# Attention with normalized keys: the squares of the keys on ScalarE, and the sums and the fold of the norms later in the step

## The diff under test

ScalarE computes the squares from PSUM right behind its copy of the key piece, and GpSimd's squares are gone. The projection of the next piece now waits for both, and ScalarE's square waits until the sum two pieces before has freed its buffer. The sums of pieces 2 and 3 move from parts 6 and 0 to parts 0 and 1 of the next step, and the fold, the mean squares, the power and the turn of the norms each move one part later (FOLD_AT = 1).

```diff
--- before.py
+++ after.py
@@ -392,7 +392,9 @@
 
     KEY_AT = {1: 0, 3: 1, 4: 2, 5: 3}
     VALUE_AT = [{0: 0, 2: 1, 4: 2, 6: 3}, {0: 4, 2: 5, 4: 6}]
-    SUM_AT = {3: 0, 5: 1, 6: 2}
+
+    SUM_AT = {3: (2, 0), 5: (2, 1), 0: (1, 2), 1: (1, 3)}
+    FOLD_AT = 1
 
     SLOTS_OF = [1 + max(i for i, s in enumerate(SLOTS) if TILES[s[0]][0] < z) for _, z in CHUNKS]
 
@@ -663,15 +665,6 @@
                 pool.wait_ge(q_hi_ready, at(b, h, 0, 1, 1))
                 pool.tensor_tensor(q_lo[:, h], q_raw[:, h], q_hi[:, h], ALU.subtract).then_inc(q_lo_ready, 1)
 
-            def squares(b, h, g):
-
-                a, z = CHUNKS[g]
-                pool.wait_ge(kT_raw_ready, at(b, h, 2, NC, g + 1))
-
-                wait_from(pool, k_summed, at(b, h, 2, NC, g - 1))
-                pool.tensor_tensor(k_sq[:, g % 2, 0:z - a], kT_raw[:, g % 2, 0:z - a], kT_raw[:, g % 2, 0:z - a],
-                                   ALU.mult).then_inc(k_squared, 1)
-
             def split_keys(b, h, g):
 
                 a, z = CHUNKS[g]
@@ -692,10 +685,9 @@
                     for hh in range(KH):
                         split_queries(0, hh)
                 for j in range(NS):
-                    if norm and j == 1:
+                    if norm and j == FOLD_AT + 1:
                         inverse_norms(b, h)
                     if project and j in KEY_AT:
-                        squares(b, h, KEY_AT[j])
                         split_keys(b, h, KEY_AT[j])
                     if project and j in KEY_AT and next_context(b, h):
                         split_context(b + 1, KEY_AT[j])
@@ -737,9 +729,11 @@
                 a, z = CHUNKS[g]
                 act.wait_ge(kT_ready, at(b, h, 2, NC, g + 1))
 
-                wait_from(act, k_squared, at(b, h, 2, NC, g - 1))
                 wait_from(act, kT_lo_ready, at(b, h, 2, NC, g - 1))
                 act.activation(kT_raw[:, g % 2, 0:z - a], kT_ps[:, 0:z - a], ACT.Copy).then_inc(kT_raw_ready, 1)
+
+                wait_from(act, k_summed, at(b, h, 2, NC, g - 1))
+                act.activation(k_sq[:, g % 2, 0:z - a], kT_ps[:, 0:z - a], ACT.Square).then_inc(k_squared, 1)
 
             def values_hi(b, h, i):
 
@@ -885,17 +879,17 @@
                         output(b, h)
                     if scores and j in SCORES:
                         scale_scores(b, h, *SCORES[j][0])
-                    if norm and j == 0:
-                        sum_squares(b, h, 1, NC - 1)
+                    if j in SUM_AT and SUM_AT[j][0] == 1 and norm:
+                        sum_squares(b, h, *SUM_AT[j])
                     if project and j in KEY_AT:
                         keys_hi(b, h, KEY_AT[j])
                     if project and j in VALUE_AT[h % 2]:
                         values_lo(b, h, VALUE_AT[h % 2][j])
-                    if norm and j == 2:
+                    if norm and j == FOLD_AT + 2:
                         turn_norms(b, h)
                     if scores and j in SCORES:
                         scale_scores(b, h, *SCORES[j][1])
-                    if norm and j == 0:
+                    if norm and j == FOLD_AT:
                         mean_squares(b, h)
                     if scores and j in COMPLETE:
 
@@ -908,8 +902,8 @@
                         dve.tensor_scalar(shift[:, q:q + 1], row_max[:, q:q + 1],
                                           rqb[:, h * QT + q:h * QT + q + 1], -1.0, ALU.mult, ALU.mult
                                           ).then_inc(shift_ready, 1)
-                    if project and j in SUM_AT:
-                        sum_squares(b, h, 2, SUM_AT[j])
+                    if j in SUM_AT and SUM_AT[j][0] == 2 and project:
+                        sum_squares(b, h, *SUM_AT[j])
                     if values and j == 0:
                         denominators(b, h)
 
@@ -928,6 +922,7 @@
                     pe.wait_ge(c_lo_ready, (b + 1) * NC + (g + 1))
 
                 wait_from(pe, kT_raw_ready, at(b, h, 2, NC, g))
+                wait_from(pe, k_squared, at(b, h, 2, NC, g))
                 n = 0
                 for w, cs in ((wk_hi, c_hi), (wk_hi, c_lo), (wk_lo, c_hi)):
                     for c in range(C):
@@ -959,7 +954,7 @@
 
                 pe.wait_ge(k_summed, at(b, h, 1, NC, NC))
 
-                wait_from(pe, s_copied, at(b, h, 0, NSC, 0))
+                wait_from(pe, s_copied, at(b, h, 0, NSC, 2 * FOLD_AT))
                 pe.matmul(sums_ps, fold[:].rearrange("p r e -> p (r e)"), k_part[:], start=True, stop=True
                           ).then_inc(sums_ready, 1)
 
@@ -969,7 +964,7 @@
                 pe.wait_ge(kT_lo_ready, at(b, h, 0, NC, c + 1))
                 pe.wait_ge(q_lo_ready, at(b, h, 0, 1, 1))
                 wait_from(pe, s_copied, at(b, h, 0, NSC, n - 1))
-                if norm and n == 3:
+                if norm and n == 2 * FOLD_AT + 3:
                     pe.wait_ge(k_ms_ready, at(b, h, 1, Q32, Q32))
                 for i, (x, y) in enumerate(((q_hi, kT_hi), (q_hi, kT_lo), (q_lo, kT_hi))):
                     last = pe.matmul(s_bank(n)[:, 0:z - a], x[:, h, q * P:(q + 1) * P], y[:, h % 2, a:z],
```

## The program it belongs to

```python
# x: (32, 64, 256); ctx: (32, 1601, 256); 16 query heads, 4 key heads, 128 numbers each
def rms_norm(x, w, eps=1e-06):
    var = jnp.mean(x * x, axis=-1, keepdims=True)
    return w * (x * jax.lax.rsqrt(var + eps))

q = rms_norm((layernorm(x) @ Wq).reshape(B, S, 16, 128), q_norm_w)
k = rms_norm((ctx @ Wk).reshape(B, S_enc, 4, 128), k_norm_w)
v = (ctx @ Wv).reshape(B, S_enc, 4, 128)
k, v = repeat(k, 4), repeat(v, 4)              # four query heads share one key head
probs = softmax(einsum('bqhd,bkhd->bhqk', q, k) / sqrt(128))
x = x + einsum('bhqk,bkhd->bqhd', probs, v).reshape(B, S, 2048) @ Wo
```

## Where the time went without the edit

| what | before |
|---|---|
| median of 3 runs (lowest to highest) | 3859.49 us (3855.47 to 3860.98) |
| the profiled execution, its own time | 3848.29 us |
| its span in the profile | 3846.5 us |
| busy over the span: TensorE, VectorE, ScalarE, GpSimd | 86%, 64%, 49%, 52% |
| busy from 190 to 3250 us (3060 us): TensorE, VectorE, ScalarE, GpSimd | 2831.51, 2139.88, 1648.01, 1607.90 us |
| mean granted clock of TensorE from 190 to 3250 us | 0.97 |
| granted clock, 1600 to 1623, 1623 to 1646, 1646 to 1669 us | 0.93, 1.00, 1.00 |
| GpSimd's squares, 512 of them | 484.6 us, 947 ns each |
| ScalarE's copies of key pieces, 512 of them | 251.2 us, 491 ns each |

### Profiler output for the unedited kernel

How to read it: one execution, slowest core, us unless ns; L and a number is a source line. 1 busy time by engine, 2 the same in 40 slices (tenths; PEclk the granted TensorE clock), 3 DMA queues, 4 the chain that set the end, 5 groups by cost and what they waited for, 6 DMA issues and landing times. The chain is left out here.

```text
span 3846.5 us, 82732 instructions
## 1 busy us (share of the span) xinstructions
PE 3316.2 (86%) x22408; PEld 3143.2 (82%) x22408; DVE 2471.2 (64%) x6787; ACT 1880.4 (49%) x3584; POOL 1997.2 (52%) x1719
## 2 busy tenths in 40 slices
PE   7689999999999999999999999999999985875264
PEld 5489999989999999999999999999999984764254
DVE  7567777777777777777777777777777763554122
ACT  5445555555555555555555555555555552221132
POOL 1465555555555555555555555555555532264686
PEclk9899999999999999999999999999999997887687
DMA  3312222222222222222222222222222217230488
GB/s 122 133 65 71 70 71 78 71 76 80 70 70 70 73 76 71 75 70 70 70 72 77 71 70 70 70 70 70 75 76 70 70 50 172 64 68 12 109 197 198
DMA packets 299195, 315.43 MB, mean 82 GB/s; under 512 B 132976, under 2 KB 250608, under 8 KB 298736
## 3 DMA queue, kind: packets, MB, share of 16 engines
q1 hardware_dynamic: 282608, 296.64, 26.0%
q0 software_dynamic: 16384, 16.89, 2.5%
HBM read 261.43 MB, written 52.04 MB: 81 GB/s over the span
## 5 line engine op out<-in xcount | busy, mean ns | idle before, releaser
L672 POOL TENSOR_TENSOR attn_k_sq<-attn_kT_raw 128x416 f32<-128x416 f32 (+1 forms) x512 | 484.6, 947 | 782.7 <-ACT attn_kT_raw L742 605.3
L1006 PE MATMUL attn_o_ps<-attn_pT,attn_v_hi 128*128 128x256 f32 (+1 forms) x3328 | 653.7, 288 | 92.9 <-DVE attn_oT L852 91.4
L769 ACT ACTIVATE attn_pT<-attn_pT 128x512 fp32r<-128x512 f32 (+1 forms) x896 | 504.6, 563 | 441.3 <-PE attn_pT L989 435.0
L1006 PEld LDWEIGHTS attn_o_ps<-attn_pT,attn_v_hi 128*128 128x128 f32 (+1 forms) x3328 | 560.8, 191 | 117.0 <-DVE attn_pT L882 87.0
L867 DVE CUSTOM_DVE_ANT_0 attn_probs<-attn_s,attn_krb 128x416 f32<-128x416 f32 (+1 forms) x1024 | 576.7, 563 | 88.3 <-PE attn_s L975 83.9
L731 ACT ACTIVATE attn_probs<-attn_probs,attn_shift,attn_rqb 128x801 f32<-128x801 f32 (+1 forms) x512 | 540.3, 1055 | 146.1 <-DVE attn_shift L908 138.4
L882 DVE TENSOR_TENSOR attn_pT<-attn_pT 128x512 fp32r<-128x512 f32 (+1 forms) x896 | 570.1, 636 | 58.7 <-ACT attn_pT L769 50.2
L686 POOL TENSOR_TENSOR attn_k_r<-attn_k_ms,attn_neg_half 128x13 f32<-128x13 f32 x128 | 310.9, 2429 | 563.8 <-DVE attn_k_ms L815 563.8
L753 ACT ACTIVATE attn_v_hi<-attn_v 128x512 fp32r<-128x512 f32 (+1 forms) x448 | 253.8, 567 | 601.8 <-PE attn_v L953 593.1
L831 DVE TENSOR_TENSOR attn_v_lo<-attn_v,attn_v_hi 128x512 fp32r<-128x512 f32 (+1 forms) x448 | 291.0, 650 | 377.0 <-ACT attn_v_hi L753 375.5
L989 PE MATMUL attn_pT<-attn_ident,attn_probs 128*128 128x128 f32 (+1 forms) x3328 | 514.6, 274 | 0.0
(11 more groups left out here) (199 smaller groups left out, 6569.1 us busy)
## 6 DMA issues: line engine op xcount, KB each, us to landing
attn_krb<-scratch_krow SPq DMA_DIRECT2D x256, 416.0 KB, 5.0
attn_c_raw<-ctxT SPq DMA_DIRECT2D x32, 1602.0 KB, 7.1
scratch_qT<-query_qw SPq DMA_DIRECT2D x16, 1024.0 KB, 4.4
attn_q_raw<-scratch_qT SPq DMA_DIRECT2D x32, 512.0 KB, 3.3
attn_rden_b<-scratch_rden SPq DMA_DIRECT2D x128, 128.0 KB, 4.6
scratch_oT<-attn_oT SPq DMA_DIRECT2D x128, 128.0 KB, 1.7
rec_oT<-scratch_oT SPq DMA_DIRECT2D x32, 512.0 KB, 7.0
scratch_krow<-attn_k_rT SPq DMA_DIRECT2D x512, 1.6 KB
```

What stands on the lines that cost most here:

```text
L672: pool.tensor_tensor(k_sq[:, g % 2, 0:z - a], kT_raw[:, g % 2, 0:z - a], kT_raw[:, g % 2, 0:z - a], ALU.mult).then_inc(k_squared, 1)
L769: act.activation(pT[:rows, bank, 0:n, 0], pT_ps[bank][:rows, 0:n], ACT.Copy).then_inc(pT_hi_ready, 1)
L1006: last = pe.matmul(o_ps[:], v[:n, hh // 2, t, head], pT[:n, bank, i, low], start=t == 0 and n3 == 0, stop=t == NT - 1 and n3 == 2)
```

## Timing with the edit

New time over old: 1.026, so slower.

| | before | after |
|---|---|---|
| median of four runs (lowest to highest) | 3858.48 us (3855.47 to 3860.98) | 3958.56 us (3953.97 to 3963.55) |
| ratio, 95% interval | 1 | 1.026 (1.0242 to 1.0278) |
| span of the profiled execution | 3846.5 us | 3961.8 us |
| busy: TensorE, VectorE, ScalarE, GpSimd | 3316.2, 2471.2, 1880.4, 1997.2 us | 3361.3, 2409.4, 2071.8, 1542.7 us |
| granted clock, 600 to 2800 us | 0.98 | 0.99 |

The account below looks back on a forecast made before the run. TensorE was taken to set the attention stage's pace, waiting mid-run only for the fold's sums and the output. Terms -90 + 95 + 50 + 15 = +70 us, with some 20 us back from the clock, gave 3910 us, range 3810 to 3985.

Parts of the forecast that it names:

- The fold's wait goes, -90 us: TensorE's wait for the last sum before the fold vanishes when both move one part later: -90 us.
- The output comes later, +95 us: ScalarE's last square waits for VectorE's second sum, delaying the output TensorE awaits: about 0.75 us a step, +95 us.
- The key bank is freed later, +50 us: The one key bank frees only after copy and square, delaying TensorE's next projection about 0.4 us in most steps: +50 us.
- GpSimd's square brings nothing by itself: Taking the square, about 0.95 us, off half-idle GpSimd was claimed to gain nothing by itself.
- The strongest way to the other side: Longer output waits absorb the projection waits and the clock holds without a fold wait: about 3790 us; faster had chance 0.26.
- the three costs: Costs from ScalarE's squares: later output +95 us, later key bank +50 us, the step with the context perhaps +15 us.
- What the step with the context costs apart: The step where ScalarE also rounds the next context is already full: perhaps +15 us.
- The 20 us that were taken off for the clock: The granted clock, 0.93 in the step after a 1.72 us fold wait, could give back some 20 us.

## Afterwards

### Why the prediction was right in direction, and which term of it failed

The prediction was 3910 us, slower by some 50 us, with a range of 3810 to 3985; the change took the kernel from 3858.48 to 3958.56 us, slower by 100.

**The main cause.** Two waits of TensorE, each worth some 100 us. The square of a step's last key piece must wait for a buffer, so ScalarE stands for about 0.93 us at the end of each step and the output, which TensorE waits for, comes later: with four buffers of squares in place of two, and nothing else changed, the changed kernel takes 3853.63 us (1.0013 of the kernel before, 1.0000 to 1.0026). And the gain that could have paid for it did not come, because the last sum of squares was moved later together with the fold that waits for it: with the two moved sums put back and only the fold later, the changed kernel takes 3845.41 us (0.9976, 0.9964 to 0.9988). With both put right it takes 3742.39 us (0.9701, 0.9684 to 0.9717), so these are two separate waits. Against the kernel before, timed in the same rounds, the changed kernel is at 1.026, so the buffers give back 2.5 points of that ratio and the sums 2.8.

**"The fold's wait goes, -90 us."** This is the term that failed. TensorE's wait for the last sum went from 66.0 to 56.8 us in 2200 us, and by TensorE's groups of matmuls the step saved 0.90 us at the fold's old place and lost 0.77 us at the new one: 0.13 us a step, some 17 us. I had compared TensorE's work between the score and the fold with one sum of VectorE's, and not VectorE's whole queue. Moved into part 1, the sum stands behind 6.1 us of VectorE's queue since the output (1631.54 to 1637.64 in one step, 0.65 us of it waiting for ScalarE); in the sum's old place it was 3.3 us (1628.14 to 1631.44 in one step of the kernel before). Which of the two moved sums does more the runs don't separate, as both were put back together. Who made the squares does not matter for this: with the late places and GpSimd's squares the wait is 56.6 us, and the kernel took 3876.07 us, no faster than before (1.0063, 1.0041 to 1.0085).

**"The output comes later, +95 us."** The mechanism held: ScalarE stands until the second sum's end just as forecast, and taking that stand away gave back 105 us. The size of the wait was smaller: by TensorE's groups the distance from the first score to the product behind the output grew by 0.49 us a step, 63 us; in the forecast it was 0.75 us. Where a step ends with a values projection it grew by 0.41 us, and 0.35 us were forecast. The other steps were forecast to hide nothing of 1.0 to 1.5 us; they grew by 0.75 us, and by only 0.39 us where ScalarE also rounds the next context, as the kernel before already lost time there (see GpSimd's square below). The forecast had read ScalarE's 1.03 us from copy to copy in such a step, without its rounding of the context; in the other steps the distance was 0.56 or 0.87 us.

**"The key bank is freed later, +50 us."** The size was seen (0.46 us a step more between a turn and the next key projection, 59 us), but it is not a cost that can be taken away by itself. A kernel that squares the copy in SBUF and frees the bank earlier took 3996.69 us, 38 us more than the changed kernel: its squares start 0.59 us after the copy instead of 0.40 us, and TensorE's wait for the output grew from 101.8 to 134.0 us. The bank alone was not priced; the fastest kernel, with four buffers and the two sums put back, still has its 0.73 us between the turn and the projection of part 4, as the changed kernel.

**"GpSimd's square brings nothing by itself."** The traces speak against it. GpSimd's subtraction of the next context stands behind its squares, and in the kernel before it runs into VectorE's rounding of the step's last key piece: between 600 and 2800 us that rounding took 1.8 to 2.2 us in 18 of the 24 steps with the context, and 0.34 us in the other 6. The step behind took 26.70 us on the mean in the first case and 24.14 us in the second: 1.36 us more up to the product behind the output, the rest in the products and the fold behind it, at a granted clock of 0.93 and not 1.00. That is 46 us in 2200 us, and by estimate some 60 us in the whole run. After the change no rounding takes over 0.6 us. So the change had a gain that the forecast put at nothing. In the changed kernel it hardly shows, as ScalarE's stand makes the output late in the same steps (3.65 us from the first score to the product behind the output, 3.26 us in the kernel before); with four buffers it does (2.37 us). No run takes GpSimd's square away alone, so what it is worth is not priced apart.

**The strongest way to the other side**, that longer output waits would take up the projection waits and the kernel get faster, did not happen. The step lost at both places.

**The sum.** What each part costs depends on what is there already. With the squares on ScalarE and everything else in its old place the kernel took 4023.54 us (1.0436, 1.0417 to 1.0455), 169 us more than the kernel before in the same rounds, near the 160 us that the three costs were forecast at (95, 50 and 15). From there the late places give back 65 us (4023.54 to 3958.56), not 90, and with the two sums left in place the late fold gave back 178 us (to 3845.41). That the costs come out near their forecast is in part luck: one part of them was a longer wait for the fold (85.3 us of waiting in its old place, 66.0 before), and the stretched roundings went at the same time. The gain was cut short by the sums. What the step with the context costs apart (15 us forecast) the runs don't show. The 20 us that were taken off for the clock are not shown apart either: between 600 and 2800 us the granted clock rose from 0.98 to 0.99, by estimate some 20 us of that stretch, and the measured 169 and 65 us already hold it. So the some 50 us that the forecast was short are about 10 at the costs, 25 at the gain, and 20 that it took off for the clock.

**Reading busy time.** TensorE's busy time rose from 3316.2 to 3361.3 us for the same 22408 matmuls, at a granted clock no lower, so part of the new waiting is booked as work: the waits put 4.6 us on the key bank between 600 and 2800 us, where the distance from turn to projection grew by 0.46 us a step, some 42 us in that stretch. The Trainium skill, in the page Perfetto Trace Analysis (its opening note), calls matmul busy time a bad metric for how close a kernel is to its limit, because matmuls are pipelined. This trace agrees that it misleads, with those 45 us more for the same work.

### What to carry to other kernels

Here moving a consumer later gained only when its producer stayed: look at what its engine has queued ahead of the producer in the new place, from the last event that both engines share, and compare the two lengths. An instruction that is put into the queue of an engine on the critical path brings its waits with it, so the buffer that it writes must be free when it is reached; in the changed kernel two more buffers were worth 105 us, and two sums left where they were 113 us. Work on an engine that is half idle is not free for that: ask what its next instructions will run into once it is there, as GpSimd's subtraction ran into VectorE's rounding here. When two repairs each give back a whole loss, run them together before calling either of them the cause.

### What the runs showed of the hardware that I had not expected

VectorE's rounding of a key piece, SBUF to SBUF, takes 0.38 us (0.34 us for the short last piece), but in the kernel before 42 of 378 (600 to 2800 us) took over 0.6 us, 53 us more in all. Two of them, in VectorE's timeline of the kernel before, GpSimd's timeline at that time, and TensorE's next product behind the output:

```profile
621.80 1.29 DVE L798 CAST attn_kT_hi<-attn_kT_raw 128x416 fp32r<-128x416 f32 x1 [0.52 <-ACT attn_kT_raw L742]
...
624.66 2.16 DVE L798 CAST attn_kT_hi<-attn_kT_raw 128x354 fp32r<-128x354 f32 x1 [0.92 <-ACT attn_kT_raw L742]
...
620.88 1.98 POOL L658 TENSOR_TENSOR attn_c_lo<-attn_c_raw,attn_c_hi 128x832 fp32r<-128x832 f32 x1
...
624.67 1.95 POOL L658 TENSOR_TENSOR attn_c_lo<-attn_c_raw,attn_c_hi 128x832 fp32r<-128x832 f32 x1
...
628.39 0.47 PE L1006 MATMUL attn_o_ps<-attn_pT,attn_v_hi 128*128 128x256 f32 x2 [2.82 <-DVE attn_oT L852]
```

Each rounding ends just after GpSimd's subtraction of the context, 0.2 us after its end, and so do all 42 (0.20 to 0.24 us). TensorE's wait for the output behind the second one is 2.82 us; in a step with a rounding of 0.34 us it was 1.42 us (1651.82). Behind the long wait the granted clock was 0.50, the lower level of 1.2 GHz, from 629.3 to 631.3 us, and two products of a values projection took 0.63 us together (at 629.52), where they take 0.40 us at a granted clock of 1.00, the level of 2.4 GHz (at 1630.12). Without GpSimd's squares GpSimd starts the subtraction earlier (after the change 1.6 us before the rounding of a last piece), and none of 365 roundings takes over 0.6 us; 46 of them begin in its last 0.2 to 0.4 us and take 0.44 to 0.59 us. With GpSimd's squares and the late places 110 of 376 take over 0.6 us, and 62 of these end with GpSimd's square instead. What this is worth in the kernel's time was not measured by a run of its own; the steps of the kernel before, compared with each other, put the stretched last pieces at 46 us in 2200 us. The Trainium skill, in SBUF — State Buffer, section Who interferes with whom, says that a VectorE cast in a two-port mode and GpSimd share a pair of ports that one of them holds for a whole instruction while the other is blocked. The trace agrees for GpSimd's subtraction and square, with 2.16 us in place of 0.34, but not for its power -1/2: 89 roundings of the kernel before run wholly within such an instruction of 2.43 us and take 0.37 us.

And on ScalarE a square of 416 columns that reads the copy just before it in SBUF started 0.58 to 0.61 us after that copy's start (270 times), and one that reads PSUM, as the copy does, 0.40 to 0.42 us after it (274 times): 0.19 us more behind the dependence.
